# Attention blocks: transposes moved next to the scores on TensorE, and the copy of the turned half moved ahead of the fetch of the values on VectorE

### Which function is being tuned?

```python
q, k, v = projections(x)                      # 16 heads of 64
s = einsum('bhqd,bhkd->bhqk', q, k)           # + bias and causal mask (layer 0), * scale (layers 1 and 3)
p = softmax(s, axis=-1)
out = einsum('bhqk,bhkd->bhqd', p, v)         # heads side by side
x = layernorm(x + out @ wo)
```

### Which lines change?

On TensorE transposes(i - 3) is issued directly behind scores(i) and the first projection, ahead of values(i - 4) and of the side work. On VectorE copy_out(i - 3) is issued directly behind invert(i - 1), ahead of the side work and of take_out(i - 4). No instruction is added or taken away, and no wait, size or buffer differs. ScalarE's and GpSimd's programs are the same.

```diff
@@ TensorE, in step i @@
                             scores(i)
                         if rope is None and todo:
                             project(todo[0])
+                        if 0 <= i - 3 < n_it:
+                            transposes(i - 3)
                         if 0 <= i - 4 < n_it:
                             values(i - 4)
                         if side is not None:
                             side.tensor(pe, i)
-                        if 0 <= i - 3 < n_it:
-                            transposes(i - 3)
                         for n in todo[1:]:
                             project(n)
@@ VectorE, in step i @@
                             row_max(i)
                         if 0 <= i - 1 < n_it:
                             invert(i - 1)
+                        if 0 <= i - 3 < n_it:
+                            copy_out(i - 3)
                         if side is not None:
                             side.vector(dve, i)
                         if 0 <= i - 4 < n_it:
                             take_out(i - 4)
-                        if 0 <= i - 3 < n_it:
-                            copy_out(i - 3)
                         for n in todo:
                             take_item(n)
```

### What did one profiled run look like?

How to read it: one execution, slowest core, us unless ns; L and a number is a source line. 1 busy time by engine, 2 the same in 40 slices (tenths; PEclk the granted TensorE clock), 3 DMA queues, 4 the chain that set the end, 5 groups by cost and what they waited for, 6 DMA issues and landing times. The chain is left out here.

```text
span 4604.9 us, 67749 instructions
## 1 busy us (share of the span) xinstructions
PE 3232.7 (70%) x22126; PEld 2053.7 (45%) x22126; DVE 2710.9 (59%) x8508; ACT 1861.3 (40%) x5201; POOL 1000.3 (22%) x1235
## 2 busy tenths in 40 slices
PE   5888886676677676676567667767875676667666
PEld 3544544444444454454344334344444454445444
DVE  4756655064565456455456565556566677666766
ACT  1545543132333243243223333323354556455645
POOL 1434433042143134134000000000021222022203
PEclk9989998788888798798778787878887888788888
DMA  2000001200000000000000000000000000000000
GB/s 88 4 3 3 5 3 57 85 3 3 1 3 4 3 1 4 3 0 4 35 1 0 0 0 0 0 0 0 0 1 3 3 0 3 3 3 0 3 3 2
DMA packets 21342, 38.89 MB, mean 8 GB/s; under 512 B 2172, under 2 KB 16541, under 8 KB 19928
## 3 DMA queue, kind: packets, MB, share of 16 engines
q1 hardware_dynamic: 18792, 31.82, 2.0%
q0 software_dynamic: 2304, 4.37, 0.4%
HBM read 27.86 MB, written 8.68 MB: 8 GB/s over the span
## 5 line engine op out<-in xcount | busy, mean ns | idle before, releaser
L678 POOL TENSOR_TENSOR prob<-prob,rsum 128x512 f32<-128x512 f32 x512 | 521.5, 1039 | 837.6 <-DVE rsum L613 837.6
L530 PE MATMUL banks<-probT,bigC 128*64 128x256 f32 (+1 forms) x3072 | 391.7, 375 | 137.6 <-ACT probT L735 80.0
L492 PE MATMUL banks<-bigB,bigA 64*128 64x256 f32 (+1 forms) x3072 | 417.5, 393 | 78.5 <-ACT prob L714 32.4
L600 DVE TENSOR_REDUCE nmax<-banks 128x4 f32<-128x1024 f32 x256 | 313.5, 1225 | 129.9 <-PE banks L492 129.6
L492 PEld LDWEIGHTS banks<-bigB,bigA 64*128 64x128 f32 x3072 | 258.5, 196 | 204.0 <-issue 66.3
L530 PEld LDWEIGHTS banks<-probT,bigC 128*64 128x64 f32 x3072 | 195.4, 137 | 322.8 <-ACT probT L735 202.2
L714 ACT ACTIVATE prob<-banks,nmax,tiny 128x256 f32<-128x256 f32 x512 | 284.3, 567 | 75.3 <-DVE nmax L607 69.8
L714 ACT ACTIVATE prob<-banks,nmax 128x256 f32<-128x256 f32 x512 | 238.3, 478 | 130.1 <-DVE nmax L600 130.1
L735 ACT ACTIVATE probT<-banks 128x512 f32<-128x512 f32 (+1 forms) x384 | 214.3, 558 | 159.3 <-PE banks L509 159.0
L624 DVE COPY probT<-banks 128x512 f32<-128x512 f32 (+1 forms) x384 | 246.9, 643 | 41.1 <-PE banks L509 37.0
L509 PEld LDWEIGHTS banks<-w_const,prob 64*128 64x128 f32 x5632 | 210.4, 141 | 117.8 <-issue 79.5
(11 more groups left out here) (409 smaller groups left out, 6942.2 us busy)
## 6 DMA issues: line engine op xcount, KB each, us to landing
home_l<-in_l1f SPq DMA_DIRECT2D x1, 2321.5 KB, 13.0
bigA<-in_l0f SPq DMA_DIRECT2D x4, 578.0 KB, 3.9
bigB<-in_l0f SPq DMA_DIRECT2D x4, 578.0 KB, 6.1
home_l<-in_l2f SPq DMA_DIRECT2D x1, 2312.0 KB, 9.9
home_l0a<-in_l3a SPq DMA_DIRECT2D x1, 2120.0 KB, 8.9
home_l0a<-in_l0a SPq DMA_DIRECT2D x1, 2048.0 KB, 10.7
slots<-prob SPq DMA_DIRECT2D x2, 1024.0 KB, 7.5
bigC<-rpe_rows SPq DMA_DIRECT2D x1, 2048.0 KB, 8.0
```

Source lines behind the costliest of these rows:

```text
L492: mm = nc.tensor.matmul(bank[2 * (i % 2) + e][:, qc * S:qc * S + keys[qc]], bigA[half(e), c, b * S + qc * P:b * S + qc * P + P], keys_of(c ...
L530: mm = nc.tensor.matmul(bank[6][half(e), q0:S], bigC[:, b * SC + kc, v_col(2 * c + e):v_col(2 * c + e) + HD], probT[:, i % 2, e, kc * S:kc ...
L600: reduced = dve.tensor_reduce(nmax[:, i, :, :], banks[:, 2 * (i % 2):2 * (i % 2) + 2, :] .rearrange("p e (q t) -> p e q t", q=SC), op=ALU. ...
L678: pool.tensor_tensor(v, v, rsum[:, i, e, :].unsqueeze(2).broadcast_to([P, SC, S]), ALU.mult)\
```

### What were the times without the change?

| | us | share of the span |
|---|---|---|
| median of 3 runs | 4613.14 | |
| the profiled execution's own time | 4606.74 | |
| its span | 4604.9 | |
| TensorE matmul busy | 3232.7 | 70% |
| VectorE busy | 2710.9 | 59% |
| ScalarE busy | 1861.3 | 40% |
| GpSimd busy | 1000.3 | 22% |
| mean granted TensorE clock | 0.842 of full | |
| values, L530, matmul busy | 391.7 | |
| scores, L492, matmul busy | 417.5 | |
| transposes, L509, matmul busy | 260.4 | |
| copy of the turned half on ScalarE, L735, busy | 214.3 | |
| copy of the turned half on VectorE, L624, busy | 246.9 | |

### What was predicted before the run?

The prediction took a loop over three engines, not one engine, to bound the steady steps; 20 us from the drains plus 8 from layer 0 came off 4613 us, giving 4585 us, range 4558 to 4609.

### What happened to the run time?

Slower: a run takes 0.61% more time than it did.

| | before | after |
|---|---|---|
| median of the runs, us | 4610.37 | 4636.32 |
| profiled execution's span, us | 4604.9 | 4632.9 |
| mean granted TensorE clock | 0.842 | 0.836 |
| TensorE matmul busy, us | 3232.7 | 3274.1 |

The kernel is slower by 26 us: the ratio is 1.0061, with a 95% interval of 1.0043 to 1.0078. 4585 us had been forecast. (4610.37 us is the median of all runs of the kernel before, those made beside the new one included.)

What follows compares the result with a forecast made beforehand.

Steps and rivals of the forecast that it cites:

- 20 from the drains: Drain of each of 24 attentions: values of the step before run while ScalarE's copy is made, saving about 0.85 us each.
- 8 from layer 0: Layer 0 beyond the drains: VectorE's copy, moved ahead of side work and take_out, recovers a fifth of TensorE's 39.2 us wait.
- The loop keeps its length: Steady steps of layers 1 and 3: values and transposes both still follow ScalarE's copy before the next scores; no gain expected.
- The slower outcome that was named: Steady steps: take_out, last on VectorE, delays row_max 0.1 us in 384 steps, 38 us, giving 4623 us; slower: chance 0.09.

### Why was the prediction wrong?

The forecast was 28 us less (4585 us): 20 from the drains, the four steps that empty the pipeline behind the last scores, and 8 from layer 0. The kernel took 26 us more.

The main cause of the 26 us is the new order of TensorE in the steady steps, those with scores. With both orders changed in these steps alone and the drain left as it was, the kernel took 4632.02 us, 1.0048 times the one before (1.0031 to 1.0064); with both changed in the drain alone it took 4617.15 us (1.0018). Most of it shows in layer 3. A period there, from the first reciprocal of VectorE in one attention to that in the next, with the feed-forward part between, grew by 3.4 us (156.97 to 160.39 us), 24 us over seven periods; with TensorE's order alone changed it grew as much, to 160.38 us, and with VectorE's alone it was 157.01. Only part of that is the loop itself: the eleven steps from the 5th to the 16th reciprocal of an attention are 7.4 us longer over the eight attentions of layer 3, and 6.2 us over those of layer 1. The larger rest stands outside the steps, where TensorE spent 7.8 us more of each period at 1.2 GHz. How 0.92 us in the steps of one attention becomes 3.4 us in its period stays open: with longer transposes (128 rows instead of 64) layer 3's steps were 1.7 us longer than after the change, and the period was 160.4 us all the same.

1. **"The loop keeps its length": this step failed.** The forecast said that behind ScalarE's copy come the same two blocks, values and transposes, before the next scores, so that their order does not matter. The traces show 1.56 us from the start of the values over the transposes to the start of the scores, and 1.65 from the transposes over the values to the scores; with what follows, a turn of the loop, two steps of layer 1, went from 5.67 to 5.85 us. The order decides which boundary stands behind the wait. Transposes and scores have one tile shape (64*128), the values another (128*64). In the old order the cheap boundary, transposes to scores, is on the loop; in the new one it is scores to transposes, just ahead of the wait, where what it saves is lost in waiting. What shows it: with transposes of 128 rows (128*128, a shape of their own) layer 3's eleven steps took 36.24 us in the old order and 36.32 in the new, where 64-row transposes had given 33.64 and 34.56. And in the kernel before, the same 64-row transposes hold TensorE 0.55 us up to scores (64*128) but 0.64 up to the output projection (128*128), while 128-row transposes hold it 0.93 us up to the projection and 1.02 up to scores: a next block of the same shape starts 0.09 us earlier in both. The Trainium skill says in "TensorEngine Tiling (Array Packing)", section Key Properties, that changing the tiling mode drains TensorE. These boundaries agree with it.

2. **A gain of 0.85 us in the drain of each of 24 attentions was forecast; one of 0.6 to 0.7 us came in nine of them.** Layer 1 gained 0.70 us in each of its eight, 5.6 us in all, by the mechanism that was forecast: the values of the step before run while the copies are made. The one group of layer 0 without side work (normalisation and routing of the group before) gained 0.61 us. In its seven groups with side work the drain became 0.67 us longer, since the transposes wait up to 1.71 us for GpSimd's scaling, and values that could run stand behind them. The forecast looked at one drain of layer 1 and carried it over. Layer 3's drain would have gained 0.6 us (14.60 to 14.00, as five attentions show with the new orders in the drain alone), but the clock fell in it in all eight, and it became 0.64 us longer. Together the drains cost 3.6 us instead of giving 20.

3. **8 us beyond the drain were counted for layer 0; it was 2.6.** From the 1st to the 5th reciprocal layer 0's attentions became 0.9 us shorter in all, and from there to the 16th 1.7 us. TensorE had stood 39.2 us in front of the values for VectorE's copy, which the change puts ahead of the side work and of the fetch of the values (take_out). But the values also need the buffer that this fetch hands back, and it stands behind the side work as before: TensorE now stands there 27.9 us, each time until 0.21 us after the fetch has ended, and 16.7 us in front of the transposes for GpSimd. The forecast named ScalarE's copy and the next maximum as what would be waited for; it was the fetch and GpSimd.

4. **The clock was left out, which puts it at nothing.** The mean granted clock went from 0.842 to 0.836, which is about 60 us more at 1.2 GHz. Between the attentions of layer 3, in code that the change does not touch, 9.8 us were lost, and between those of layer 0 4.9 us: two gaps of 17.4 us before became 20.0, with 13.7 us at 1.2 GHz in each instead of 6.8. What moves the falls is not settled. In the drain of layer 3 TensorE had stood still for 1.82 us before the clock fell, and before the change for 1.66 us without a fall. The length of that wait alone does not decide it: with the drain alone changed the clock fell in three of eight drains after 1.70 us each, and with the steps alone changed in three of eight after 1.79 to 1.80, while the other five drains of each kernel had the same waits (1.69 to 1.71 and 1.76 to 1.79 us) without a fall. That the new order in the steps goes with 8 to 10 us more at the lower clock in each period of layer 3 was seen in three kernels with 64-row transposes; with 128-row transposes it was not (51.2 us with the old orders, 49.4 with the new).

5. **The slower outcome that was named had the wrong cause.** Its time, 4623 us, lay nearer to the 4636 us measured than the forecast did, by luck: VectorE's take_out, now last, should have delayed the next maximum. With VectorE's order put back to the old one, layer 3's steps stayed at 34.56 us, and in the kernel after the change VectorE stands idle in front of its maximum, waiting for the scores (174 us in all, before 130).

The two halves belong together. With TensorE's order alone changed the kernel took 4661.73 us (1.0114), with VectorE's alone 4683.43 us (1.0159): an engine that waits for the later of two products first cannot hand back the earlier one's buffer.

### What carries over to other kernels?

Where a loop over several engines bounds the step, look at what one engine does between the wait that ends last and the instruction that closes the loop, boundary by boundary: in this kernel it was worth 0.09 us a step to have two blocks of one tile shape meet behind the wait and the change of shape ahead of it. When one engine's order is changed, change the order of the engine that consumes it with it, and check in each stage who is late, as a block queued behind a late producer is late too. Before counting a wait as saved, look at every semaphore that the waiting block needs: the next one may end hardly earlier, as the fetch did in layer 0. A change of some tenths of a microsecond can go with other falls of the clock (here 0.92 us in the steps of an attention with 3.4 us in its period), so read the granted clock by stage before adding up stages.

### What did the runs show of the hardware that was not expected?

- The same 16 transposes (64*128) occupy TensorE 0.55 us up to the next block if that is scores (64*128), 0.60 to 0.64 us if it is values (128*64), and 0.64 us if it is the output projection (128*128); 8 transposes of 128*128 occupy it 0.93 us up to the projection and 1.02 up to scores. Scores behind 64-row transposes take 1.08 us, behind values 1.13 us. In steps without a wait the sum of the three is the same in both orders within 0.03 us (2.59 and 2.57 us in layer 1).
- Whether the clock falls in layer 3's drain is not told by TensorE's wait ahead of it: 1.70 us went with a fall and without one in one execution, and so did 1.79 us in another.
- Code stays as it is and its time moves with the clock: layer 3's drain takes 14.00 us at the full clock and 15.29 with one fall in it, in one and the same execution.
- 8 transposes of 128 rows take about 1.0 us, 16 of 64 rows, which turn as much, 0.55 to 0.64.
